# Feed-forward weights rounded and split straight from their integers, tile 0 ahead of x, and x's second half turned in a bank of its own

## The chip, the cores and the metric

The kernel runs on one core of a Trainium2 chip. The metric is the device time of one execution in microseconds, lower is better. Several executions are timed and their median is given. One further execution was taken with the hardware profiler; all rows come from that one.

## The reference

For 32 batch rows of 256 tokens with 512 features, the reference adds a gated cross attention and then a gated feed-forward layer to x, each on a layer norm of x:

```python
x = x + tanh(g_xattn) * xattn(layernorm(x), ctx, ctx, mask, Wq, Wk, Wv, Wo, bo)
n = layernorm(x)                                   # (32, 256, 512)
wg, wu, wd = (w.astype(f32) / 127 for w in (w_gate, w_up, w_down))   # int32, -127..127; hidden size 1536
x = x + tanh(g_ffn) * ((silu(n @ wg.T) * (n @ wu.T)) @ wd.T)
```

Attention has 16 heads of 32 features, rotary positions and a causal mask. The change lies in the feed-forward layer alone. Its weights come as int32.

## The kernel before, in words

The kernel has two phases, one after the other. `attention_phase` writes x after attention to a scratch tensor in DRAM. `ffn_phase` reads it back row by row.

**Numbers in two parts.** TensorE works in fp32r, which keeps fewer bits than fp32. So each operand is held as a rounded part (`_hi`, written by ScalarE with `Copy`) and the rest (`_lo`, written by VectorE as the value minus the rounded part). A product is made of hi times hi, hi times lo and lo times hi.

**Tiles.** The hidden size of 1536 is cut into 12 tiles (`HT`), counted by `k`. For each tile `gate_up` computes gate and up (into one of three PSUM banks `gu_ps`), ScalarE takes a tanh (`tanh`, L958), VectorE forms silu and the hidden values (`silu` L1052, `hidden` L1059), ScalarE rounds them (`round_hidden`, L963), VectorE splits them (`split_hidden`, L1065), and `down` multiplies them into the two banks of `down_ps` of that row. On TensorE the order within a step is `gate_up` of tile k, then `down` of tile k-2; after tiles 9 and 10 come the four transposes each of the next row's x (`transpose`, L1166).

**The first row.** In row 0 the weights are prepared while they are used. For each tile SP loads gate, up and down weights (768 KB, L901) into one of three buffers of `w_stage`. VectorE makes floats of the integers in place (`float_weights`, L1006), ScalarE rounds them to `ffn_hi` (`round_weights`, L967), VectorE subtracts to `ffn_lo` (`split_weights`, L1010). Then ScalarE squares and sums the low part (`check_weights`, L972), writing over the buffer; SP's next load into that buffer waits for this check. In the loop of row 0, step k prepares tile k+2, and on ScalarE also checks tile k+1. `gate_up` of row 0 waits for the split of its tile and uses both parts. Behind row 0 the sums are added up, a flag tells whether any low part is not zero, and TensorE branches: if all are zero, rows 1 to 31 leave out the products with the low part of the weights.

**Ahead of row 0.** x of row 0 is loaded, VectorE takes its statistics and normalises it (L1040), TensorE transposes it in two halves (`u` = 0 and 1; four 128x128 blocks each) into one bank, `ffn_tr_ps`. ScalarE rounds each half (`round_x`, L951), VectorE splits it (`split_x`, L1046). The second half's transposes wait for `split_x` of the first half, as the bank is the same. The queues in this stretch are, in order:

```python
ScalarE:  round_x(0)  round_weights(0)  round_x(1)  round_weights(1)  check_weights(0)
VectorE:  float_weights(0)  split_x(0)  split_weights(0)  split_x(1)  float_weights(1)  split_weights(1)
```

The order on every engine is the order in which the code is written; semaphores hold an instruction, and all behind it on its engine, until what it needs is there.

Of the kernel before, what the change touches and what calls it, by code (L numbers as in the profile page):

```python
# [8 lines left out]
F32 = mybir.dt.float32  # L9
F32R = mybir.dt.float32r  # L10
I32 = mybir.dt.int32
ALU = mybir.AluOpType
ACT = mybir.ActivationFunctionType
AX = mybir.AxisListType

P = 128
# [6 lines left out]
HT = HID // P  # L23
# [45 lines left out]
def each_batch(body):  # L69

    for row in range(B):
        body(Batch(row))
# [743 lines left out]
def ffn_phase(nc, x2_dram, g_ffn, w_ffn, ident, out_dram):  # L816
    with ExitStack() as ctx:
        def sb(name, shape, dt=F32):
            return ctx.enter_context(nc.sbuf_tensor(name, shape, dt))

        def pb(name):
            return ctx.enter_context(nc.psum_tensor(name, [P, 512], F32))

        def sem(name):
            return ctx.enter_context(nc.semaphore(name))
# [3 lines left out]
        w_hi = sb("ffn_hi", [P, HT, 3, D], F32R)  # L829
        w_lo = sb("ffn_lo", [P, HT, 3, D], F32R)  # L830
        w_stage = sb("w_stage", [P, 3, 3, D])
        x2 = sb("x2", [P, 2, TT, D])
        xn = sb("ffn_xn", [P, TT, D])
        xt_hi = sb("ffn_xt_hi", [P, 2, KT, S], F32R)
        xt_lo = sb("ffn_xt_lo", [P, 2, KT, S], F32R)
# [17 lines left out]
        down_ps = [[pb(f"down_ps{c}{t}") for t in range(TT)] for c in range(2)]  # L853
        gu_ps = [pb(f"gu_ps{n}") for n in range(3)]
        tr_ps = pb("ffn_tr_ps")

        consts_loaded = sem("ffn_consts_loaded")
        gate_ready = sem("ffn_gate_ready")
        gate_scaled = sem("ffn_gate_scaled")
        w_loaded = [sem(f"w_loaded{n}") for n in range(3)]  # L860
        w_float = sem("w_float")
        w_rounded = sem("w_rounded")
        w_split = sem("w_split")
        w_checked = sem("w_checked")
# [13 lines left out]
        x_split = sem("ffn_x_split")  # L878
# [64 lines left out]
        @block.scalar  # L943
        def _(act):
            act.wait_ge(consts_loaded, 32)
            nc.scalar.activation(gate[:, :], gate[:, :], ACT.Tanh).then_inc(gate_ready, 1)

            def round_x(b, u):
                if b.exists:
                    act.wait_ge(x_transposed, b.count(2, u + 1))  # L950
                    nc.scalar.activation(xt_hi[:, b.c, 2 * u:2 * u + 2, :], tr_ps[:, :].rearrange("p (k s) -> p k s", k=2),  # L951
                                         ACT.Copy).then_inc(x_rounded, 1)

            def tanh(b, k):

                act.wait_ge(silu_done, b.count(HT, k - 1))
                act.wait_ge(gu_done, b.count(HT, k + 1))
                nc.scalar.activation(th[:, k % 2, :], gu_ps[k % 3][:, 0:S], ACT.Tanh, scale=0.5 * DEQ).then_inc(tanh_done, 1)  # L958

            def round_hidden(b, k):  # L960
                act.wait_ge(down_step, b.count(HT, k - 2))
                act.wait_ge(hid_done, b.count(HT, k + 1))
                nc.scalar.activation(hid_hi[:, k % 3, :], hid[:, k % 2, :], ACT.Copy).then_inc(hid_rounded, 1)  # L963

            def round_weights(k):
                act.wait_ge(w_float, k + 1)
                nc.scalar.activation(w_hi[:, k, :, :], w_stage[:, k % 3, :, :], ACT.Copy).then_inc(w_rounded, 1)  # L967

            def check_weights(k):

                act.wait_ge(w_split, k + 1)
                nc.scalar.activation(w_stage[:, k % 3, :, :], w_lo[:, k, :, :].bitcast(F32), ACT.Square,  # L972
                                     accum_out=lo_squares[:, k:k + 1]).then_inc(w_checked, 1)

            for u in range(2):
                round_x(Batch(0), u)
                round_weights(u)
            check_weights(0)

            def body(b):  # L980
                for k in range(HT):
                    tanh(b, k)
                    if k:
                        round_hidden(b, k - 1)
                    elif (b + -1).exists:
                        round_hidden(b + -1, HT - 1)
                    if b.is_first and k + 2 < HT:
                        round_weights(k + 2)
                    if b.is_first and k + 1 < HT:
                        check_weights(k + 1)  # L990
                    if k in (9, 10):
                        round_x(b + 1, k - 9)

            each_batch(body)
            round_hidden(Batch(B - 1), HT - 1)

        @block.vector
        def _(dve):
# [2 lines left out]
            nc.vector.tensor_scalar(gate[:, :], gate[:, :], DEQ, None, ALU.mult).then_inc(gate_scaled, 1)  # L1001
            nc.vector.memset(ones[:, :], 1.0).then_inc(ones_ready, 1)

            def float_weights(k):
                dve.wait_ge(w_loaded[k % 3], 16 * (k // 3 + 1))
                nc.vector.tensor_copy(w_stage[:, k % 3, :, :], w_stage[:, k % 3, :, :].bitcast(I32)).then_inc(w_float, 1)  # L1006

            def split_weights(k):
                dve.wait_ge(w_rounded, k + 1)
                nc.vector.tensor_tensor(w_lo[:, k, :, :], w_stage[:, k % 3, :, :], w_hi[:, k, :, :].bitcast(F32),  # L1010
                                        ALU.subtract).then_inc(w_split, 1)

            def statistics(b):
# [7 lines left out]
            def statistics_there(b):  # L1021
                if b.exists:
                    dve.wait_ge(stats_ready, b.count(1, 1))
# [12 lines left out]
            def normalise(b, t):  # L1036
                if b.exists:
                    dve.wait_ge(x_transposed, b.count(2, 0))
                    dve.wait_ge(rstd_ready, b.count(1, 1))
                    nc.vector.tensor_scalar(xn[:, t, :], x2[:, b.c, t, :], moments[:, t, 0:1], rstd[:, t:t + 1],  # L1040
                                            ALU.subtract, ALU.mult).then_inc(xn_ready, 1)

            def split_x(b, u):
                if b.exists:
                    dve.wait_ge(x_rounded, b.count(2, u + 1))
                    nc.vector.tensor_tensor(xt_lo[:, b.c, 2 * u:2 * u + 2, :], tr_ps[:, :].rearrange("p (k s) -> p k s", k=2),  # L1046
                                            xt_hi[:, b.c, 2 * u:2 * u + 2, :].bitcast(F32), ALU.subtract).then_inc(x_split, 1)

            def silu(b, k):
# [27 lines left out]
            variance(first)  # L1077
            for t in range(TT):
                normalise(first, t)
            float_weights(0)  # L1080
            split_x(first, 0)
            split_weights(0)
            split_x(first, 1)
            float_weights(1)
            split_weights(1)
            dve.wait_ge(gate_scaled, 1)

            def body(b):
                for k in range(HT):
                    if k == 7:  # L1090
                        statistics_there(b + 1)
                    if k == 2 and (b + -1).exists:
                        for t in range(TT):
                            output(b + -1, t)
                    if b.is_first and k + 2 < HT:
                        float_weights(k + 2)
                    silu(b, k)
                    if k:
                        split_hidden(b, k - 1)
                    elif (b + -1).exists:  # L1100
                        split_hidden(b + -1, HT - 1)
                    hidden(b, k)
                    if b.is_first and k + 2 < HT:
                        split_weights(k + 2)
                    if k == 6:
                        statistics(b + 1)
                    if k == 7:
                        aggregate(b + 1)
                        variance(b + 1)
                    if k == 8:  # L1110
                        for t in range(TT):
                            normalise(b + 1, t)
                    if k in (9, 10):
                        split_x(b + 1, k - 9)
                if b.is_first:

                    dve.wait_ge(w_checked, HT)
                    nc.vector.reduce_sum(lo_total[:, :], lo_squares[:, :], axis=AX.X).then_inc(lo_summed, 1)
                    dve.wait_ge(lo_counted, 1)
                    nc.vector.tensor_scalar(lo_any[:, :], tr_ps[0:1, 0:1], 0.0, None, ALU.is_gt).then_inc(lo_flag, 1)  # L1120

            each_batch(body)
            last = Batch(B - 1)
# [5 lines left out]
        def _(pe):  # L1129
# [28 lines left out]
            def transpose(b, u):  # L1158
                if b.exists:
                    pe.wait_ge(xn_ready, b.count(TT, TT))  # L1160

                    pe.wait_ge(x_split, b.count(2, u))
                    for k in range(2):
                        for t in range(TT):
                            at = (k * TT + t) * P
                            last = nc.tensor.transpose(tr_ps[:, at:at + P], xn[:, t, (2 * u + k) * P:(2 * u + k + 1) * P],  # L1166
                                                       identity[:, :])
                    last.then_inc(x_transposed, 1)

# [86 lines left out]
```

## Time and profile before

| | us |
|---|---|
| median of 3 runs | 2422.27 |
| lowest and highest run | 2421.96, 2422.55 |
| the profiled execution | 2420.72 |
| its span, from its first to its last instruction | 2418.9 |
| start of `ffn_phase` in the span | about 1249.6 |
| TensorE busy in the span | 2331.7 |
| VectorE, ScalarE, GpSimd busy | 1458.7, 1158.7, 853.9 |

Times inside the rows count from the start of the span. PE is TensorE, PEld its weight loads, DVE VectorE, ACT ScalarE, POOL GpSimd, SP the engine that issues the transfers. The end of a matmul is modelled, so neighbouring matmuls overlap in the rows; the distance from start to start is what one costs.

### The profile page before, as it was taken

The page shows a single profiled execution, that of the slowest core. Times are in us where ns is not written, and L with a number is a line of the kernel's source. Part 1 is how long each engine was busy: PE and PEld are TensorE (multiplying, and loading weights), DVE is VectorE, ACT ScalarE, POOL GpSimd, SP SyncE. Part 2 cuts the span into 40 slices and gives each one's busy share as a digit, 9 for nine tenths or more (in the row PEclk, how much of TensorE's full clock was granted, in tenths as well). Part 3 has the DMA queues.
Part 4 walks back from the last instruction along what each step waited for, and adds up shares of the span by engine and source line. Part 5 has one row for each costly group of instructions (what it writes and reads, how often), then busy time and mean ns, then how long its engine had stood idle before and what let it go on. Part 6 is the DMA issues. An engine that isn't in the chain of part 4 may idle for free. (4 is left out here: it accounts for less than half of the span.)

```text
span 2418.9 us, 51286 instructions
## 1 busy us (share of the span) xinstructions
PE 2331.7 (96%) x17786; PEld 2099.4 (87%) x17786; DVE 1458.7 (60%) x4641; ACT 1158.7 (48%) x3819; POOL 853.9 (35%) x838
## 2 busy tenths in 40 slices
PE   4999999999999999999958999999999999999999
PEld 4888888888888888888747999999999999999998
DVE  3667677776666666676637555555555555555554
ACT  2666666666676676666736222222222222222222
POOL 5767767767667667677410000000000000000000
PEclk9999999999999999999979999999999999999999
DMA  5887788887888887888823100010011000100100
GB/s 156 143 156 144 142 155 142 145 157 142 149 153 142 149 147 141 156 140 148 125 90 116 36 36 22 33 36 36 18 36 36 31 23 36 36 27 27 36 36 18
DMA packets 97411, 223.52 MB, mean 92 GB/s; under 512 B 16512, under 2 KB 21120, under 8 KB 96640
## 3 DMA queue, kind: packets, MB, share of 16 engines
q1 hardware_dynamic: 97152, 220.20, 45.6%
q8 instruction: 146, 2.39, 0.5%
q14 instruction: 113, 0.93, 0.2%
HBM read 85.92 MB, written 33.55 MB: 49 GB/s over the span
## 5 line engine op out<-in xcount | busy, mean ns | idle before, releaser
L958 ACT ACTIVATE th<-gu_ps 128x256 f32<-128x256 f32 x384 | 148.0, 385 | 766.1 <-PE gu_ps L1142 766.1
L1142 PE MATMUL gu_ps<-ffn_xt_hi,ffn_hi 128*128 128x256 f32 x3072 | 500.0, 285 | 8.6 <-issue 5.2
L1142 PE MATMUL gu_ps<-ffn_xt_lo,ffn_hi 128*128 128x256 f32 x3072 | 493.0, 283 | 0.0
L1142 PEld LDWEIGHTS gu_ps<-ffn_xt_hi,ffn_hi 128*128 128x128 f32 x3072 | 444.1, 190 | 39.3 <-issue 9.6
L408 ACT ACTIVATE prob<-prob,neg_max 128x128 f32<-128x128 f32 (+1 forms) x1024 | 452.5, 445 | 20.5 <-DVE neg_max L578 20.3
L1052 DVE SCALAR_TENSOR_TENSOR silu<-th,gu_ps 128x256 f32<-128x256 f32 x384 | 161.8, 421 | 493.0 <-ACT th L958 493.0
L1142 PEld LDWEIGHTS gu_ps<-ffn_xt_lo,ffn_hi 128*128 128x128 f32 x3072 | 423.7, 191 | 0.0
L938 POOL TENSOR_TENSOR ffn_rstd<-ffn_var_eps,ffn_minus_half 128x2 f32<-128x2 f32 x32 | 22.7, 709 | 1094.1 <-DVE ffn_var_eps L1034 1094.1
L423 ACT ACTIVATE probt<-probt_ps 128x384 f32<-128x384 f32 x384 | 188.8, 492 | 350.9 <-PE probt_ps L767 348.9
L578 DVE CUSTOM_DVE_ANT_0 prob<-score_ps,mask_sb 128x128 f32<-128x128 f32 (+1 forms) x1024 | 319.6, 349 | 21.5 <-PE score_ps L752 21.2
L1154 PE MATMUL down_ps<-ffn_hi,hid_lo 128*128 128x512 f32 x768 | 304.7, 397 | 0.0
L1154 PE MATMUL down_ps<-ffn_hi,hid_hi 128*128 128x512 f32 x768 | 302.4, 394 | 0.4 <-DVE hid_lo L1065 0.4
L767 PE MATMUL probt_ps<-identity,prob 128*128 128x128 f32 x1536 | 262.1, 280 | 8.7 <-ACT probt L423 6.1
L408 ACT ACTIVATION_READ_ACCUMULATOR prob<-prob,neg_max 128x1 f32 x1024 | 194.9, 190 | 0.0
L362 POOL TENSOR_TENSOR ot_lo<-out_sb,ot_hi 128x256 fp32r<-128x256 f32 x128 | 94.3, 737 | 271.3 <-ACT ot_hi L468 271.3
L339 POOL TENSOR_TENSOR rope_sum<-rope_sum,rope_sin 128x256 f32<-128x256 f32 x256 | 184.6, 741 | 1.0 <-DVE rope_sin L530 1.0
L589 DVE COPY probt<-probt_ps 128x384 f32<-128x384 f32 x128 | 71.5, 558 | 168.8 <-PE probt_ps L767 168.8
L767 PEld LDWEIGHTS probt_ps<-identity,prob 128*128 128x128 f32 x1536 | 159.8, 141 | 11.1 <-ACT probt L423 8.1
L1065 DVE TENSOR_TENSOR hid_lo<-hid,hid_hi 128x256 fp32r<-128x256 f32 x384 | 163.1, 425 | 1.6 <-ACT hid_hi L963 0.6
L699 PE MATMUL proj_ps<-ctx_hi,wk_hi 128*128 128x256 f32 x512 | 156.6, 306 | 6.5 <-POOL ctx_lo L320 4.9
L1154 PEld LDWEIGHTS down_ps<-ffn_hi,hid_hi 128*128 128x128 f32 x768 | 146.1, 190 | 17.0 <-DVE hid_lo L1065 0.9
L1154 PEld LDWEIGHTS down_ps<-ffn_hi,hid_lo 128*128 128x128 f32 x768 | 144.2, 188 | 17.9
(103 smaller groups left out, 5131.9 us busy)
## 6 DMA issues: line engine op xcount, KB each, us to landing
k_stack<-kt_hi SPq DMA_DIRECT2D x256, 128.0 KB, 4.2
q_stack<-qt_hi SPq DMA_DIRECT2D x256, 128.0 KB, 6.0
ctx_raw<-in_ctx_t SPq DMA_DIRECT2D x32, 512.0 KB, 5.6
x_raw<-in_x SPq DMA_DIRECT2D x32, 512.0 KB, 6.7
k_stack<-kt_lo SPq DMA_DIRECT2D x128, 128.0 KB, 4.6
q_stack<-qt_lo SPq DMA_DIRECT2D x128, 128.0 KB, 6.8
x_res<-in_x SPq DMA_DIRECT2D x32, 512.0 KB, 7.0
x_scratch<-x_res SPq DMA_DIRECT2D x32, 512.0 KB, 3.1
```

The source lines that it names most:

```text
L339: last = nc.gpsimd.tensor_tensor(rope_sum[:, u, odd, :], rope_sum[:, u, odd, :], rope_sin[:, u, 1 - odd, :], ALU.add)
L362: nc.gpsimd.tensor_tensor(ot_lo[:, g, :], out_sb[:, g % 2, :], ot_hi[:, g, :].bitcast(F32), ALU.subtract).then_inc(out_split, 1)
L408: last = nc.scalar.activation(prob[:, h % 4, lo:hi], prob[:, h % 4, lo:hi], ACT.Exp, bias=neg_max[:, h % 4, t:t + 1], scale=-1.0, accum_ou ...
L423: nc.scalar.activation(probt[:, h % 8, :], probt_ps[:, 0:3 * P], ACT.Copy).then_inc(probt_copied_act, 1)
L578: last = nc.vector.tensor_tensor_reduce(out=prob[:, n, lo:hi], in0=score_ps[h % 2][:, lo:hi], in1=mask_sb[:, b.c, lo:hi], scale=-SCALE, sc ...
L699: last = nc.tensor.matmul(bank_of(name, b, u)[:, tile * S:(tile + 1) * S], wt[:, k, cols], mv[:, k, :], start=(i == 0), stop=(i == len(ste ...
L767: last = nc.tensor.transpose(probt_ps[:, k * P:(k + 1) * P], prob[:, h % 4, k * P:(k + 1) * P], identity[:, :])
L958: nc.scalar.activation(th[:, k % 2, :], gu_ps[k % 3][:, 0:S], ACT.Tanh, scale=0.5 * DEQ).then_inc(tanh_done, 1)
L1052: nc.vector.scalar_tensor_tensor(silu2[:, k % 2, :], th[:, k % 2, :], 1.0, gu_ps[k % 3][:, 0:S], ALU.add, ALU.mult).then_inc(silu_done, 1)
L1065: nc.vector.tensor_tensor(hid_lo[:, k % 3, :], hid[:, k % 2, :], hid_hi[:, k % 3, :].bitcast(F32), ALU.subtract).then_inc(hid_split, 1)
L1142: last = nc.tensor.matmul(gu_ps[k % 3][:, w * S:(w + 1) * S], weights[:, k, w, i * P:(i + 1) * P], xt[:, b.c, i, :], start=(n == 0), stop= ...
L1154: last = nc.tensor.matmul(down_ps[b.c][t][:, :], hid_part[:, k % 3, t * P:(t + 1) * P], weights[:, k, WD, :], start=(k == 0 and n == 0), s ...
```

## The change

The float copy of the weights goes: `float_weights` and its semaphore are removed, `round_weights` waits for the load itself and reads the integers, and so does `split_weights`. Ahead of row 0, ScalarE rounds tile 0 before both halves of x and tile 1 behind them; VectorE splits tile 0 before both halves of x. The second half of x of row 0 is transposed into `down_ps[1][0]`, a bank that the `down` of row 1 is the first to use, and does not wait for the split of the first half. In later rows x is turned as before.

```diff
--- before.py
+++ after.py
@@ -854,11 +854,14 @@
         gu_ps = [pb(f"gu_ps{n}") for n in range(3)]
         tr_ps = pb("ffn_tr_ps")
 
+        def turned(b, u):
+
+            return down_ps[1][0] if b.is_first and u else tr_ps
+
         consts_loaded = sem("ffn_consts_loaded")
         gate_ready = sem("ffn_gate_ready")
         gate_scaled = sem("ffn_gate_scaled")
         w_loaded = [sem(f"w_loaded{n}") for n in range(3)]
-        w_float = sem("w_float")
         w_rounded = sem("w_rounded")
         w_split = sem("w_split")
         w_checked = sem("w_checked")
@@ -948,7 +951,7 @@
             def round_x(b, u):
                 if b.exists:
                     act.wait_ge(x_transposed, b.count(2, u + 1))
-                    nc.scalar.activation(xt_hi[:, b.c, 2 * u:2 * u + 2, :], tr_ps[:, :].rearrange("p (k s) -> p k s", k=2),
+                    nc.scalar.activation(xt_hi[:, b.c, 2 * u:2 * u + 2, :], turned(b, u)[:, :].rearrange("p (k s) -> p k s", k=2),
                                          ACT.Copy).then_inc(x_rounded, 1)
 
             def tanh(b, k):
@@ -963,8 +966,8 @@
                 nc.scalar.activation(hid_hi[:, k % 3, :], hid[:, k % 2, :], ACT.Copy).then_inc(hid_rounded, 1)
 
             def round_weights(k):
-                act.wait_ge(w_float, k + 1)
-                nc.scalar.activation(w_hi[:, k, :, :], w_stage[:, k % 3, :, :], ACT.Copy).then_inc(w_rounded, 1)
+                act.wait_ge(w_loaded[k % 3], 16 * (k // 3 + 1))
+                nc.scalar.activation(w_hi[:, k, :, :], w_stage[:, k % 3, :, :].bitcast(I32), ACT.Copy).then_inc(w_rounded, 1)
 
             def check_weights(k):
 
@@ -972,9 +975,10 @@
                 nc.scalar.activation(w_stage[:, k % 3, :, :], w_lo[:, k, :, :].bitcast(F32), ACT.Square,
                                      accum_out=lo_squares[:, k:k + 1]).then_inc(w_checked, 1)
 
+            round_weights(0)
             for u in range(2):
                 round_x(Batch(0), u)
-                round_weights(u)
+            round_weights(1)
             check_weights(0)
 
             def body(b):
@@ -1001,13 +1005,9 @@
             nc.vector.tensor_scalar(gate[:, :], gate[:, :], DEQ, None, ALU.mult).then_inc(gate_scaled, 1)
             nc.vector.memset(ones[:, :], 1.0).then_inc(ones_ready, 1)
 
-            def float_weights(k):
-                dve.wait_ge(w_loaded[k % 3], 16 * (k // 3 + 1))
-                nc.vector.tensor_copy(w_stage[:, k % 3, :, :], w_stage[:, k % 3, :, :].bitcast(I32)).then_inc(w_float, 1)
-
             def split_weights(k):
                 dve.wait_ge(w_rounded, k + 1)
-                nc.vector.tensor_tensor(w_lo[:, k, :, :], w_stage[:, k % 3, :, :], w_hi[:, k, :, :].bitcast(F32),
+                nc.vector.tensor_tensor(w_lo[:, k, :, :], w_stage[:, k % 3, :, :].bitcast(I32), w_hi[:, k, :, :].bitcast(F32),
                                         ALU.subtract).then_inc(w_split, 1)
 
             def statistics(b):
@@ -1043,7 +1043,7 @@
             def split_x(b, u):
                 if b.exists:
                     dve.wait_ge(x_rounded, b.count(2, u + 1))
-                    nc.vector.tensor_tensor(xt_lo[:, b.c, 2 * u:2 * u + 2, :], tr_ps[:, :].rearrange("p (k s) -> p k s", k=2),
+                    nc.vector.tensor_tensor(xt_lo[:, b.c, 2 * u:2 * u + 2, :], turned(b, u)[:, :].rearrange("p (k s) -> p k s", k=2),
                                             xt_hi[:, b.c, 2 * u:2 * u + 2, :].bitcast(F32), ALU.subtract).then_inc(x_split, 1)
 
             def silu(b, k):
@@ -1077,11 +1077,9 @@
             variance(first)
             for t in range(TT):
                 normalise(first, t)
-            float_weights(0)
+            split_weights(0)
             split_x(first, 0)
-            split_weights(0)
             split_x(first, 1)
-            float_weights(1)
             split_weights(1)
             dve.wait_ge(gate_scaled, 1)
 
@@ -1092,8 +1090,6 @@
                     if k == 2 and (b + -1).exists:
                         for t in range(TT):
                             output(b + -1, t)
-                    if b.is_first and k + 2 < HT:
-                        float_weights(k + 2)
                     silu(b, k)
                     if k:
                         split_hidden(b, k - 1)
@@ -1159,11 +1155,12 @@
                 if b.exists:
                     pe.wait_ge(xn_ready, b.count(TT, TT))
 
-                    pe.wait_ge(x_split, b.count(2, u))
+
+                    pe.wait_ge(x_split, 0 if b.is_first else b.count(2, u))
                     for k in range(2):
                         for t in range(TT):
                             at = (k * TT + t) * P
-                            last = nc.tensor.transpose(tr_ps[:, at:at + P], xn[:, t, (2 * u + k) * P:(2 * u + k + 1) * P],
+                            last = nc.tensor.transpose(turned(b, u)[:, at:at + P], xn[:, t, (2 * u + k) * P:(2 * u + k + 1) * P],
                                                        identity[:, :])
                     last.then_inc(x_transposed, 1)
 
```

## Rows read from the trace of the kernel before

**Rows 1.** The page's table of engines: busy us, share, instructions.

```profile
PE 2331.7 (96%) x17786; PEld 2099.4 (87%) x17786; DVE 1458.7 (60%) x4641; ACT 1158.7 (48%) x3819; POOL 853.9 (35%) x838
```

**Rows 2.** Windows: stretch, us, busy (instructions) by engine, granted clock, DMA share, GB/s.

```profile
core 0: us, PE busy (x) PEld busy (x) DVE busy (x) ACT busy (x) POOL busy (x), PEclk, DMA share, GB/s
...
1237.95:1242.05 4.10, 4.09 (x10) 3.23 (x11) 0.00 (x0) 0.00 (x0) 2.22 (x1) 0.50 0.02 4
...
1264.18:1269.35 5.17, 5.17 (x24) 5.17 (x25) 3.40 (x3) 2.95 (x3) 0.00 (x0) 0.50 0.15 20
1277.70:1299.00 21.30, 21.30 (x151) 20.00 (x151) 18.50 (x27) 17.65 (x25) 0.00 (x0) 1.00 0.59 187
1299.00:1320.30 21.30, 18.93 (x131) 16.45 (x129) 16.49 (x31) 13.71 (x21) 1.26 (x1) 1.00 0.23 75
1325.28:1330.70 5.42, 5.42 (x21) 5.03 (x22) 1.13 (x3) 0.69 (x2) 0.00 (x0) 0.50 0.02 6
```

**Rows 3.** Timeline of TensorE in row 0: start, us, what, idle time before.

```profile
1273.38 0.71 PE L1142 MATMUL gu_ps<-ffn_xt_hi,ffn_hi 128*128 128x256 f32 x4 [0.93 <-DVE ffn_lo L1010]
...
1294.76 0.64 PE L1142 MATMUL gu_ps<-ffn_xt_hi,ffn_hi 128*128 128x256 f32 x4
...
1299.02 0.64 PE L1142 MATMUL gu_ps<-ffn_xt_hi,ffn_hi 128*128 128x256 f32 x4
...
1304.02 0.71 PE L1142 MATMUL gu_ps<-ffn_xt_hi,ffn_hi 128*128 128x256 f32 x4 [0.57 <-DVE ffn_lo L1010]
...
1309.38 0.66 PE L1166 MATMUL ffn_tr_ps<-ffn_identity,ffn_xn 128*128 128x128 f32 x4 [0.87 <-DVE ffn_xn L1040]
...
1314.53 0.63 PE L1166 MATMUL ffn_tr_ps<-ffn_identity,ffn_xn 128*128 128x128 f32 x4 [0.23 <-DVE ffn_xt_lo L1046]
```

**Rows 4.** Timelines of ScalarE and VectorE in row 0, two steps of the loop.

```profile
1290.88 1.49 ACT L967 ACTIVATE ffn_hi<-w_stage 128x1536 fp32r<-128x1536 f32 x1 [0.65 <-DVE w_stage L1006]
...
1295.09 1.49 ACT L967 ACTIVATE ffn_hi<-w_stage 128x1536 fp32r<-128x1536 f32 x1 [0.68 <-DVE w_stage L1006]
...
1292.40 1.76 DVE L1010 TENSOR_TENSOR ffn_lo<-w_stage,ffn_hi 128x1536 fp32r<-128x1536 f32 x1 [0.56 <-ACT ffn_hi L967]
1294.09 0.96 DVE L1006 CAST w_stage<-w_stage 128x1536 f32<-128x1536 int32 x1
...
1298.28 1.28 DVE L1017 BATCH_NORM_STATS2 ffn_stats<-x 128x6 f32<-128x512 f32 x2
```

**Rows 5.** Timeline of all engines ahead of the first gate/up matmul.

```profile
1258.41 0.95 DVE L1006 CAST w_stage<-w_stage 128x1536 f32<-128x1536 int32 x1
...
1258.60 1.08 PE L1166 MATMUL ffn_tr_ps<-ffn_identity,ffn_xn 128*128 128x128 f32 x4 [12.92 <-DVE ffn_xn L1040]
1259.72 0.60 ACT L951 ACTIVATE ffn_xt_hi<-ffn_tr_ps 128x512 fp32r<-128x512 f32 x1 [6.73 <-PE ffn_tr_ps L1166]
...
1260.35 0.69 DVE L1046 TENSOR_TENSOR ffn_xt_lo<-ffn_tr_ps,ffn_xt_hi 128x512 fp32r<-128x512 f32 x1 [0.98 <-ACT ffn_xt_hi L951]
...
1261.19 1.09 PE L1166 MATMUL ffn_tr_ps<-ffn_identity,ffn_xn 128*128 128x128 f32 x4 [1.50 <-DVE ffn_xt_lo L1046]
...
1263.40 0.68 DVE L1046 TENSOR_TENSOR ffn_xt_lo<-ffn_tr_ps,ffn_xt_hi 128x512 fp32r<-128x512 f32 x1
...
1264.18 1.19 PE L1142 MATMUL gu_ps<-ffn_xt_hi,ffn_hi 128*128 128x256 f32 x4 [1.91 <-DVE ffn_xt_lo L1046]
```

**Rows 6.** Weight loads: SP's first issue, us to landing (first load, all 12).

```profile
1250.98 0.43 SPq L901 DMA_DIRECT2D w_stage<-in_w_ffn  x1
...
w_stage<-in_w_ffn SPq DMA_DIRECT2D x1, 768.0 KB, 5.8
...
w_stage<-in_w_ffn SPq DMA_DIRECT2D x12, 768.0 KB, 4.2
```

**Rows 7.** Line 972, the check: ns min/median/max, first and last start.

```profile
L972 ACT ACTIVATE w_stage<-ffn_lo x12: 1467/1472/1477, 1266.4 to 1314.1; 128x1536 f32<-128x1536 f32 x12
L972 ACT ACTIVATION_READ_ACCUMULATOR w_stage<-ffn_lo x12: 182/186/194, 1267.7 to 1315.5; 128x1 f32 x12
```

**Rows 8.** Groups by line and form, VectorE's cast of the context: busy us, mean ns.

```profile
L552 DVE CAST ctx_hi<-ctx_raw 128x1024 fp32r<-128x1024 f32 x32 | 64.4, 2013 | 15.6 <-PE proj_ps L722 12.5 <-DMA ctx_raw<-in_ctx_t 3.1
```

## The prediction, made before the changed kernel ran

> **What bounds the kernel now.** I read the table of engines first. TensorE is busy 96% of the span [rows 1], so the question is only where TensorE still waits and whether the change reaches such a place. Every edit lies in the feed-forward phase and acts only on its first row, in which the weights are loaded, rounded and split, so next I read that row in stretches [rows 2]. From 1277.70 to 1299.00 TensorE is busy all 21.30 us: there is nothing to gain there. From 1299.00 to 1320.30 it is busy 18.93 of 21.30 us. From 1264.18 it works through 5.17 us at a granted clock of 0.50, which is 1.2 of its 2.4 GHz.
>
> The chain of waits draws the middle of this row as a loop of three steps: VectorE floats a tile, ScalarE rounds it, VectorE splits it, and then the next tile is floated. It is tempting to read the whole loop as the bound. The stretch above says otherwise, and so do TensorE's own instructions: the gate/up matmuls of neighbouring tiles begin at 1294.76 and 1299.02, 4.26 us apart with no idle time between [rows 3], while the loop turns in 4.21 us (roundings at 1290.88 and 1295.09) [rows 4]. The two are level by chance. Cutting the loop short therefore buys nothing for the tiles in the middle, and two things are left: the start of the row and the places where TensorE has idle time in it.
>
> **The start of the row.** The steps before the first gate/up matmul stand in [rows 5]. The four transposes of x's first half begin at 1258.60; ScalarE rounds them at 1259.72 and VectorE subtracts at 1260.35. Only then, at 1261.19, do the transposes of the second half begin, since they share the bank. When they are rounded, VectorE is in the split of tile 0, which is queued between x's two halves, and subtracts at 1263.40 only. The first gate/up matmul starts at 1264.18, 0.78 us behind that.
>
> After the change the second four transposes follow the first at once. The first four kept ScalarE waiting from 1258.60 to 1259.72, that is 1.12 us; another 1.07 us (four starts 0.27 us apart, 1.08 us busy for four in [rows 5]) brings the second half to 1260.79. ScalarE is free by then (its first rounding of x runs 0.60 us from 1259.72). It rounds until 1261.40, VectorE subtracts from 1261.42, and with the same 0.78 us the first matmul starts at 1262.20 instead of 1264.18: **1.98 us earlier.**
>
> What must be out of the way for it: the rounding and the split of tile 0, which both now stand ahead of x in their queues. On ScalarE the first rounding waits for tile 0's load, issued at 1250.98 and landing 5.8 us later, at 1256.8 [rows 6]; 1.49 us of rounding [rows 4] end at 1258.3, while x's first half reaches ScalarE at 1259.70, so 1.4 us of cover remain. Were the load later than that cover, x's rounding and all behind it would wait for it by the excess. On VectorE the split starts when the normalisation is over, where the cast stood (1258.41) [rows 5], and takes 1.76 us with 1.69 to the next instruction [rows 4]: free at 1260.10, before x's first half is rounded at 1260.32. The cast itself, 0.95 us, goes from the start and nothing waits for its going.
>
> **Tile 2.** Here an idle stretch of 0.93 us stands before the third gate/up group at 1273.38 [rows 3]. I looked for the reason and find that it stays. ScalarE takes the tanh of tile 0 ahead of the rounding of tile 2, in both kernels, and that tanh needs the first gate/up group complete. From there rounding, split and matmul follow one another as before; the cast of tile 2 was done while ScalarE waited. So this gap is carried along, 1.98 us earlier, and not closed.
>
> **Tiles 9 to 11.** Counting from the steady period: the group at 1299.02 plus 4.26 would put tile 9 at 1303.28; it starts at 1304.02, so 0.74 us late. The idle time shown ahead of it is 0.57, so 0.17 us of each stop hide in the modelled end of the matmul before. With that, 0.87 us of idle time ahead of the transposes at 1309.38 are 1.04 us, and 0.23 ahead of those at 1314.53 are 0.40 [rows 3]. Together 2.18 us. The releasers name the split of weights, the normalised x and the split of x, all on VectorE. What pushed VectorE behind is the next row's statistics, 1.28 us from 1298.28, with the cast queued behind them [rows 4]: the loop of 4.21 us had no room, so each extra instruction went straight into it.
>
> Without the cast the loop is open. ScalarE's period of 4.21 us holds 0.68 us of idle time, so its own work is 3.53 us a tile; VectorE's holds 0.56 idle and up to 0.95 of cast, leaving 2.7 to 2.8 us, and 4.0 to 4.1 with the statistics [rows 4]. Both are under TensorE's 4.26. The load of tile k+3 waits for the check of tile k and takes 4.2 us [rows 6]. That check follows the rounding of tile k+1, and the rounding of tile k+3 is two steps of 4.26 us behind that: 8.52 less 1.49 of rounding [rows 4] and 1.47 + 0.19 of check [rows 7] leaves 5.37 us, so the load stays covered by 1.2 us. The check of tile 0 moves forward with its split, so the load of tile 3 is issued earlier; no other DMA is moved, and GpSimd's queue is untouched. I take the whole 2.18 us as regained, with 0 as its other end if something keeps VectorE late.
>
> Everything behind the last gate/up group of the row (tanh, the total of the low parts, the flag, the branch) hangs on that group and moves with it unchanged.
>
> **What integers cost.** No row shows ScalarE reading int32, nor VectorE doing so in a two-input instruction. For VectorE the cast reads 1536 integers in 0.95 us [rows 5], so delivering them is quicker than the 1.76 us of the split that is to use them; I take 1.76. For ScalarE I take the 1.49 us of the same rounding from float [rows 4], and that is the lower end too. The upper end is the slowest conversion in the trace: 1024 elements in 2.01 us on VectorE [rows 8], which for 1536 would be 3.02 us, 1.53 more. ScalarE has 4.26 - 3.53 = 0.73 us a tile to spare, so up to that the price is nothing. By the Trainium skill, Vector Engine (DVE) Microarchitecture Reference, section 5.2, whose streams are uint32 and int32 unless stated, a two-source VectorE instruction takes about 1.04 ns a column plus 75 ns and ScalarE 0.83 ns plus 98 ns, which makes an estimate of 1.68 and 1.38 us for these two and a sum with no term for integers.
>
> **The sum.** 1.98 + 2.18 = 4.16, taken as 4.2 us; between 2.0 (nothing regained at the end) and 5.4 (the clock, below). The profiled execution took 2420.72 us for a span of 2418.9; less 4.2 that is 2416.5. The median of the runs is 2422.27, 1.55 above the profiled one, so the forecast is **2418.1 us**, 0.17% less. About 0.2%, 4.84 us or a time of 2417.4, is what a measurement of this kernel can tell from no change.
>
> **Rivals.** *The clock comes back sooner.* TensorE's half-clock stretches at its restarts were 4.10 us after 1237.95, 5.17 after 1264.18 and 5.42 after 1325.28 [rows 2]: so not a fixed length. The start of the row and the restart behind the branch both move, by different amounts. If both stretches became 4.10, the time at half clock would shrink by 1.07 and 1.32 us, and half of that is saved: 0.54 + 0.66 = 1.2 us, 2416.9 us in all. For it: in the first stretch the transposes now stand together and the gap before the matmuls is 1.4 us where it was 1.9. Against it: two of three stretches are above 5 us. The Trainium skill, TensorE: Matmul & The Clock Gate, Part 1, has it that the slow clock is the default and activity releases it at a moment that varies from run to run; the trace's unequal stretches agree.
>
> *The gaps at the end of the row stay.* If VectorE is late for another reason, only the start is gained, 2422.27 - 1.98 = 2420.3 us. For it: with the statistics VectorE's step is 4.0 to 4.1 of 4.26 us. Against it: that is one step, and the two steps after it have the smaller load again.
>
> *ScalarE reads integers slowly.* This one ends on the other side. Rounding 1.53 us dearer makes ScalarE 5.06 us a tile, 0.80 over TensorE, for the nine tiles 3 to 11: 7.2 us lost against 4.2 gained, 2425.3 us. It decides from 1.2 us of extra cost per rounding on (0.73 of cover and 4.2 / 9 = 0.47). Against it: in the cast, VectorE reads the same integers without a price that shows.
>
> *The change does not do what it says.* If the start is held by tile 0's load or split after all and nothing else moves, the time is 2422.3.
>
> **How the numbers follow.** The sum 0.46, with its own range 2416.9 to 2419.3; the clock 0.36, at 2415.6 to 2417.5; the gaps stay 0.10; slow integers 0.06; no effect or a mishap 0.02. Faster by more than 0.2% takes 0.34 of the clock's share and 0.14 of the sum's: 0.48. Within 0.2%: 0.32 of the sum, 0.02 of the clock, the gaps, half of the integers: 0.47. Slower: 0.05. The range takes in the case in which the gaps stay and most of the clock's case: 2415.6 to 2420.6.
>
> **What would show it.** Right: the first gate/up matmul 3.6 us behind the first transposes, not 5.6; 4.26 us from tile to tile through to the row's end, with no idle time at tiles 9 to 11; the idle stretch before the third group still about 0.9 us; rounding 1.49 and split 1.76 us. Wrong: a rounding over 2.2 us, idle time of TensorE that names the split, a rounding waiting for its load, or half-clock stretches well off 5 us.

## The result, and the profile after

| | kernel before | changed kernel |
|---|---|---|
| first timing, median of 6 runs each | 2421.57 | 2414.09 |
| ratio | | 0.9969, 95% interval 0.9957 to 0.9981 |
| its second timing: ratio | | 0.9977, interval 0.9967 to 0.9987 |
| all timed runs of the study without the single ones, median (lowest to highest) | 2420.66 of 56 (2417.27 to 2425.31) | 2414.46 of 15 (2410.92 to 2417.51) |
| profiled execution, its span | 2420.72, 2418.9 | 2415.12, 2413.3 |

The change is faster by 6.2 us in the medians, 0.26%. The forecast was 2418.1 with a range from 2415.6 on, so the time lies below the range. The table of engines answers to [rows 1]; TensorE's share has gone from 96.4 to 96.6% (the line rounds it) and VectorE has lost the 12 casts, about 10 us:

```profile
PE 2331.2 (97%) x17786; PEld 2098.7 (87%) x17786; DVE 1448.3 (60%) x4629; ACT 1159.4 (48%) x3819; POOL 851.0 (35%) x838
```

The timeline of the changed kernel ahead of the first gate/up matmul, which answers to [rows 5]:

```profile
1257.11 1.48 ACT L970 ACTIVATE ffn_hi<-w_stage 128x1536 fp32r<-128x1536 int32 x1 [3.55 <-DMA w_stage<-in_w_ffn]
...
1258.82 1.75 DVE L1010 TENSOR_TENSOR ffn_lo<-w_stage,ffn_hi 128x1536 fp32r<-128x1536 int32 x1
...
1259.01 1.09 PE L1163 MATMUL ffn_tr_ps<-ffn_identity,ffn_xn 128*128 128x128 f32 x4 [13.02 <-DVE ffn_xn L1040]
...
1259.89 1.06 PE L1163 MATMUL down_ps<-ffn_identity,ffn_xn 128*128 128x128 f32 x4
1260.14 0.60 ACT L954 ACTIVATE ffn_xt_hi<-ffn_tr_ps 128x512 fp32r<-128x512 f32 x1 [1.55 <-PE ffn_tr_ps L1163]
1260.77 0.69 DVE L1046 TENSOR_TENSOR ffn_xt_lo<-ffn_tr_ps,ffn_xt_hi 128x512 fp32r<-128x512 f32 x1 [0.19 <-ACT ffn_xt_hi L954]
1260.99 0.60 ACT L954 ACTIVATE ffn_xt_hi<-down_ps 128x512 fp32r<-128x512 f32 x1 [0.26 <-PE down_ps L1163]
...
1261.62 0.69 DVE L1046 TENSOR_TENSOR ffn_xt_lo<-down_ps,ffn_xt_hi 128x512 fp32r<-128x512 f32 x1 [0.16 <-ACT ffn_xt_hi L954]
...
1262.41 1.20 PE L1138 MATMUL gu_ps<-ffn_xt_hi,ffn_hi 128*128 128x256 f32 x4 [1.46 <-DVE ffn_xt_lo L1046]
```

From the first transposes (1259.01) to the first gate/up matmul (1262.41) it is 3.40 us, where [rows 5] have 5.58. Tile 0 was rounded by 1258.6, 1.5 us before x reached ScalarE, and its split was over when x's first half came: neither stood in the way. TensorE's timeline in row 0, which answers to [rows 3]:

```profile
1271.25 0.71 PE L1138 MATMUL gu_ps<-ffn_xt_hi,ffn_hi 128*128 128x256 f32 x4 [0.92 <-DVE ffn_lo L1010]
...
1301.14 0.64 PE L1138 MATMUL gu_ps<-ffn_xt_hi,ffn_hi 128*128 128x256 f32 x4
...
1305.40 0.60 PE L1163 MATMUL ffn_tr_ps<-ffn_identity,ffn_xn 128*128 128x128 f32 x4
1305.76 0.72 PE L1138 MATMUL gu_ps<-ffn_xt_hi,ffn_hi 128*128 128x256 f32 x4
...
1310.10 0.60 PE L1163 MATMUL ffn_tr_ps<-ffn_identity,ffn_xn 128*128 128x128 f32 x4
1310.46 0.71 PE L1138 MATMUL gu_ps<-ffn_xt_hi,ffn_hi 128*128 128x256 f32 x4
```

The stop before the third group is still there, 0.92 us; those at tiles 9 to 11 are gone (no idle time is shown in these rows, where [rows 3] have 0.57, 0.87 and 0.23). The two lines that now read integers, with ns min/median/max, answer to the roundings and splits of [rows 4]:

```profile
L970 ACT ACTIVATE ffn_hi<-w_stage x12: 1474/1478/1482, 1257.1 to 1304.9; 128x1536 fp32r<-128x1536 int32 x12
```

```profile
L1010 DVE TENSOR_TENSOR ffn_lo<-w_stage,ffn_hi x12: 1752/1758/1760, 1258.8 to 1306.4; 128x1536 fp32r<-128x1536 int32 x12
```

Integers cost nothing more on either engine: 1.48 us against 1.49, and 1.76 against 1.76. And the two half-clock stretches, as windows; the second row's window also holds the end of its stretch, hence a granted clock of 0.60, the mean of some 3.9 us at 0.50 and the rest at 1.00:

```profile
1262.41:1266.70 4.29, 4.29 (x20) 4.29 (x21) 1.76 (x1) 2.01 (x3) 0.00 (x0) 0.50 0.31 83
...
1320.89:1325.80 4.91, 4.91 (x23) 4.68 (x23) 0.64 (x2) 0.69 (x2) 0.00 (x0) 0.60 0.03 7
```

In [rows 2] these were 5.17 and 5.42 us. Both are shorter in this trace.

### The profile page after: what moved, and what is told of

The parts are those of the page before. It is cut to its first block and busy times, and to the rows that moved or that the text cites. A ratio compares the mean times of both kernels' runs of the same rounds, so it can differ in the third digit from the quotient of the medians.

```text
span 2413.3 us, 51274 instructions
## 1 busy us (share of the span) xinstructions
PE 2331.2 (97%) x17786; PEld 2098.7 (87%) x17786; DVE 1448.3 (60%) x4629; ACT 1159.4 (48%) x3819; POOL 851.0 (35%) x838
```

## The experiments

Every trace can be cut at the same events, so the feed-forward phase of each kernel stands in one table (us, worked out from start times in the timelines): **first** is the moment of x's first transposes, which the code ahead of the change decides; **a** from there to the first gate/up matmul; **b** to the first tanh (the first group, most of it at half clock); **c** to the tanh of tile 11 (the rest of row 0); **d** to the restart behind the branch; **e** to the tanh of tile 2 in row 1 (the second half-clock stretch lies in it); **f** to the end of the span.

| trace | first | a | b | c | d | e | f | a to f |
|---|---|---|---|---|---|---|---|---|
| before | 1258.60 | 5.58 | 5.50 | 48.45 | 7.15 | 10.40 | 1083.22 | 1160.30 |
| before_again | 1259.90 | 5.58 | 5.56 | 48.41 | 6.92 | 9.17 | 1083.26 | 1158.90 |
| before_third | 1257.94 | 5.59 | 5.55 | 48.42 | 7.07 | 10.54 | 1082.79 | 1159.96 |
| after | 1259.01 | 3.40 | 5.15 | 46.10 | 7.23 | 9.68 | 1082.73 | 1154.29 |
| after_again | 1256.82 | 3.40 | 4.66 | 46.12 | 6.70 | 9.62 | 1083.18 | 1153.68 |
| after_third | 1260.97 | 3.41 | 5.13 | 46.11 | 6.69 | 9.91 | 1082.78 | 1154.03 |
| ints_only | 1259.17 | 5.59 | 5.56 | 46.10 | 7.00 | 10.22 | 1083.16 | 1157.63 |
| start_only | 1259.35 | 3.40 | 5.11 | 48.43 | 6.77 | 10.37 | 1083.17 | 1157.25 |
| order_only | 1256.92 | 5.14 | 4.48 | 46.12 | 7.24 | 9.28 | 1083.12 | 1155.38 |
| bank_only | 1259.46 | 5.59 | 5.56 | 46.12 | 6.97 | 10.19 | 1083.21 | 1157.64 |
| before_warm | 1256.51 | 5.30 | 5.52 | 48.42 | 7.56 | 7.92 | 1083.17 | 1157.89 |
| keep_warm | 1261.31 | 2.91 | 4.69 | 46.12 | 7.09 | 7.91 | 1082.77 | 1151.49 |
| tile2_warm | 1259.72 | 2.91 | 4.57 | 45.16 | 7.17 | 7.92 | 1082.75 | 1150.48 |
| tile2_warm_more | 1258.35 | 2.91 | 3.21 | 45.03 | 7.00 | 7.92 | 1082.78 | 1148.85 |

**The changed kernel again.** No edit.

> The changed kernel once more, unchanged. Theory A (the gain is the earlier start, the idle time regained at tiles 9 to 11 and little else; what went beyond it in the first timing is scatter of the clock in places that the change does not touch): 4.5 to 5.5 us under the kernel before, and a spread of some 4 us over the runs. Theory B (the clock comes back sooner at both restarts because they are earlier): 7 to 8 us under it, with half-clock stretches of about 4 us after the start and after the branch in the trace, as in the first trace (4.3 and about 4.5).

Measured: 2414.62 us in the median (2412.30 to 2417.51), ratio 0.9977, interval 0.9967 to 0.9987: some 5.6 us, between the two theories and nearer to A. Its half-clock stretches are short again (b 4.66, e 9.62).

**One part at a time.** `ints_only` restores the order and the bank ahead of row 0:

```diff
-            round_weights(0)
             for u in range(2):
                 round_x(Batch(0), u)
-            round_weights(1)
+                round_weights(u)
...
-            split_weights(0)
             split_x(first, 0)
+            split_weights(0)
             split_x(first, 1)
...
-            return down_ps[1][0] if b.is_first and u else tr_ps
+            return tr_ps
...
-                    pe.wait_ge(x_split, 0 if b.is_first else b.count(2, u))
+                    pe.wait_ge(x_split, b.count(2, u))
```

> The float copy goes, but the order ahead of the first row and the shared bank are those of the kernel before. Both theories: first gate/up matmul 5.6 us behind the first transposes as before, no idle time of TensorE at tiles 9 to 11, so about 2.2 us from the last gate/up group on. A: 2.2 us under the kernel before. B: anything from 2 to 5, by where the restarts fall.

`start_only` keeps order and bank, and brings the cast back for tiles 2 to 11:

```diff
+                if k < 2:
+                    act.wait_ge(w_loaded[k % 3], 16 * (k // 3 + 1))
+                    staged = w_stage[:, k % 3, :, :].bitcast(I32)
+                else:
+                    act.wait_ge(w_float, k - 1)
+                    staged = w_stage[:, k % 3, :, :]
...
+                    if b.is_first and k + 2 < HT:
+                        float_weights(k + 2)
                     silu(b, k)
```

> The order and the second bank of the changed kernel, with tiles 0 and 1 taken from integers, but the float copy stays for tiles 2 to 11 in the loop of the first row. First gate/up matmul 3.4 us behind the first transposes, idle time at tiles 9 to 11 as before (about 2 us). A: 2.0 to 2.4 us under the kernel before. B: 2 to 5.

Measured: 2418.59 us and 0.9989 (0.9980 to 0.9998) for `ints_only`, 2417.14 and 0.9987 (0.9978 to 0.9996) for `start_only`. TensorE's timelines show the parts apart. In `ints_only` the first group waits as before, and the late transposes carry no idle time:

```profile
1264.76 1.19 PE L1137 MATMUL gu_ps<-ffn_xt_hi,ffn_hi 128*128 128x256 f32 x4 [1.91 <-DVE ffn_xt_lo L1045]
...
1308.17 0.60 PE L1162 MATMUL ffn_tr_ps<-ffn_identity,ffn_xn 128*128 128x128 f32 x4
...
1312.86 0.60 PE L1162 MATMUL ffn_tr_ps<-ffn_identity,ffn_xn 128*128 128x128 f32 x4
```

In `start_only` the first group starts after 3.40 us, and the three stops are back, almost to the hundredth:

```profile
1302.18 0.71 PE L1151 MATMUL gu_ps<-ffn_xt_hi,ffn_hi 128*128 128x256 f32 x4 [0.56 <-DVE ffn_lo L1021]
...
1307.54 0.66 PE L1176 MATMUL ffn_tr_ps<-ffn_identity,ffn_xn 128*128 128x128 f32 x4 [0.88 <-DVE ffn_xn L1051]
...
1312.70 0.63 PE L1176 MATMUL ffn_tr_ps<-ffn_identity,ffn_xn 128*128 128x128 f32 x4 [0.24 <-DVE ffn_xt_lo L1057]
```

So the two parts are independent: column c falls by 2.3 us wherever the cast is gone from the loop and nowhere else, column a by 2.2 us wherever order and bank are there together.

**Which edit makes the start.** `order_only` is the changed kernel with only the last two edits of `ints_only`'s diff: the bank is given up, the order stays. `bank_only` has only the first two: the order is given up, the bank stays.

> The changed kernel with x's second half turned in the first half's bank again, so behind its split. The order of the queues and the integers stay. First gate/up matmul 4.9 to 5.1 us behind the first transposes (3.4 in the changed kernel, 5.6 before): the bank is worth 1.5 us or more of the start and the order some 0.5.

> The changed kernel with the queues of ScalarE and VectorE ahead of the first row in the order of the kernel before; the second bank and the integers stay. The second half of x is turned early, but its rounding stands behind the rounding of tile 0 and its split behind the split of tile 0: first gate/up matmul 5.2 to 5.6 us behind the first transposes, so the bank alone gives next to nothing.

Measured: 5.14 us, a little over what was expected, and 5.59 us in column a; the single runs took 2414.13 and 2418.85 us. The bank alone gives nothing, the order alone 0.44, both 2.18. `order_only` also has the shortest b of the kernels without extra work, 4.48 us; its first group begins after 1.46 us without work on TensorE:

```profile
1262.06 1.19 PE L1138 MATMUL gu_ps<-ffn_xt_hi,ffn_hi 128*128 128x256 f32 x4 [1.46 <-issue]
```

In `bank_only` the transposes are early, and the split of tile 0 then stands where the transposes' wait stood:

```profile
1262.59 1.76 DVE L1009 TENSOR_TENSOR ffn_lo<-w_stage,ffn_hi 128x1536 fp32r<-128x1536 int32 x1 [0.68 <-ACT ffn_hi L970]
...
1264.26 0.68 DVE L1045 TENSOR_TENSOR ffn_xt_lo<-down_ps,ffn_xt_hi 128x512 fp32r<-128x512 f32 x1
...
1265.05 1.20 PE L1137 MATMUL gu_ps<-ffn_xt_hi,ffn_hi 128*128 128x256 f32 x4 [3.65 <-DVE ffn_xt_lo L1045]
```

**Taking the clock out.** `keep_warm` adds work to the changed kernel while TensorE waits; `before_warm` adds the same to the kernel before.

```diff
+            for n in range(22):
+                nc.tensor.transpose(gu_ps[2][:, 0:P], identity[:, :], identity[:, :])
             for u in range(2):
                 transpose(Batch(0), u)
...
+            for n in range(20):
+                nc.tensor.matmul(gu_ps[0][:, :], w_hi[:, 0, WG, 0:P], w_hi[:, 0, WD, :], start=True, stop=True)
             pe.wait_ge(lo_flag, 1)
```

> The changed kernel with 22 extra transposes of the identity into a free bank while TensorE waits for x, and 20 extra matmuls of 512 columns behind the flag's matmul; their results are used by nothing. If half-clock stretches are what the two restarts still cost, each of the two (4.3 and 4.5 us long) goes or gets short and gives back up to half its length: up to 2.1 + 2.2, so 2409.5 to 2412 where the changed kernel has 2414, and less scatter between runs. If the transposes come too late or the branch waits for the extra matmuls, nothing or a loss of 1 to 3 us.

> The kernel before with the same extra transposes and matmuls as in keep_warm; nothing uses their results. With no half-clock stretch in either kernel, what is left between this one and keep_warm is the change without the clock. Theory A (4.2 us of the change's gain is the start and tiles 9 to 11, the rest is the clock at the two restarts): from the first transposes to the tanh of tile 11, keep_warm's 53.7 us and 57.8 to 58.2 here, and no other difference of the feed-forward phase over 0.5 us; 4 to 5.5 us under the kernel before. Theory C (the change gains 6 us without the clock too, for instance in later rows): 60 us here or a difference of 6 in the phase.

Measured: `keep_warm` 2413.09 us, 0.9967 (0.9955 to 0.9979), above the 2409.5 to 2412 expected; `before_warm` 2417.00, 0.9983 (0.9974 to 0.9993), without one of its 11 runs, which took 9949.01 us for a reason that is not known. Behind the branch it worked in both: column e is 7.91 and 7.92. At the start it worked in part. x's transposes ran at full clock (column a of `keep_warm` is 2.91 instead of 3.40), but TensorE's timeline of `keep_warm` has the first group begin at full clock and fall back to half after one microsecond (four matmuls take 0.85 us instead of 0.48, start to start); the last row is the restart, at full clock:

```profile
1264.22 0.71 PE L1138 MATMUL gu_ps<-ffn_xt_hi,ffn_hi 128*128 128x256 f32 x4 [1.82 <-DVE ffn_xt_lo L1046]
1264.77 0.66 PE L1138 MATMUL gu_ps<-ffn_xt_lo,ffn_hi 128*128 128x256 f32 x4
1265.24 1.04 PE L1138 MATMUL gu_ps<-ffn_xt_hi,ffn_lo 128*128 128x256 f32 x4
...
1266.08 1.05 PE L1138 MATMUL gu_ps<-ffn_xt_hi,ffn_hi 128*128 128x256 f32 x4
...
1322.12 0.71 PE L1138 MATMUL gu_ps<-ffn_xt_hi,ffn_hi 128*128 128x256 f32 x4 [0.33 <-issue]
```

So `before_warm` did not do what it was built for: a to c are 59.24 us against the 57.8 to 58.2 that A expected, chiefly because b stayed at 5.52. In its trace the granted clock was 1.00 from 1257.60 to 1258.80, 0.61 on average while TensorE waited from 1259.80 to 1261.80, and 0.50 over the whole first group. What it does show is that a and c differ from `keep_warm` by 4.69 us and e by nothing once the second stretch is gone. By the medians of their runs the two kernels are only 3.9 us apart, by the phase, in one trace each, 6.4; what makes up that difference is not shown.

**More traces of the same kernels.** No edit.

> The kernel before, unchanged, for its trace. Theory A: 5.6 us from the first transposes to the first gate/up matmul and 48.4 from the first tanh to that of tile 11, as in the first trace; the two stretches with the clock in them (first gate/up matmul to first tanh, 5.5; restart to the tanh of tile 2 of row 1, 10.4) and the moment of the first transposes (1258.6) scatter by a microsecond and by several. Theory B: the two stretches are again at 5.4 to 5.6 and 10.2 to 10.6, longer than in every trace of the changed kernel.

> As before_again: A lets the two clock stretches scatter (4.4 to 5.6 and 9.3 to 10.6), B has them at 5.4 to 5.6 and 10.2 to 10.6.

> The changed kernel for its trace. Both: 3.4 us from the first transposes to the first gate/up matmul, 46.1 from the first tanh to that of tile 11. A: the clock stretches scatter as in the kernel before (4.4 to 5.6, 9.3 to 10.6). B: 4.6 to 5.2 and 9.6 to 9.7 again.

Single runs of 2420.58, 2419.70 and 2416.78 us. Column e goes to A: 9.17 in a trace of the kernel before is shorter than any of the changed kernel. Column b goes to B: 5.50 to 5.56 in every kernel whose first group begins 5.3 us or more behind the transposes, 4.5 to 5.2 in the others (3.21 with the extra transposes below). TensorE's timeline of `before_again` shows what a b of 5.56 is: all of the first group at half clock, and the next one begins so too, its first four matmuls together taking 0.66 us from start to start, between 0.48 at full clock and 0.85 at half:

```profile
1265.48 1.19 PE L1142 MATMUL gu_ps<-ffn_xt_hi,ffn_hi 128*128 128x256 f32 x4 [1.91 <-DVE ffn_xt_lo L1046]
...
1270.74 0.82 PE L1142 MATMUL gu_ps<-ffn_xt_hi,ffn_hi 128*128 128x256 f32 x4
1271.40 0.64 PE L1142 MATMUL gu_ps<-ffn_xt_lo,ffn_hi 128*128 128x256 f32 x4
...
1274.74 0.71 PE L1142 MATMUL gu_ps<-ffn_xt_hi,ffn_hi 128*128 128x256 f32 x4 [0.79 <-DVE ffn_lo L1010]
```

The part in the second group costs nothing: it comes out of the stop before the third, 0.79 us here where [rows 3] have 0.93.

**A faster version.** `tile2_warm` is `keep_warm` with the rounding and split of tile 2 moved out of the loop, on ScalarE behind tile 0's check and on VectorE behind tile 1's split; `tile2_warm_more` raises the 22 transposes to 30 and puts 9 between x's transposes and the first group.

```diff
             round_weights(1)
             check_weights(0)
+            round_weights(2)
...
             split_weights(1)
+            split_weights(2)
...
-                    if b.is_first and k + 2 < HT:
+                    if b.is_first and 0 < k < HT - 2:
                         split_weights(k + 2)
```

> The kernel keep_warm with the rounding and the split of tile 2 ahead of the first tanh, in the part before the loop. The idle stretch of 0.92 us before the third gate/up group goes: 52.7 us from the first transposes to the tanh of tile 11 where keep_warm has 53.7. If instead the split of tile 2 holds back the first silu and with it tile 1's down, idle time comes up at tile 3 or 4. 2411 to 2412.5 us.

> tile2_warm with 30 instead of 22 extra transposes ahead of x's and 9 more between x's transposes and the first gate/up group, where TensorE is idle for 1.8 us and the clock fell again in the group in the trace before. If idle time ahead of the group is what lets the clock fall: 3.1 to 3.3 us from the first gate/up matmul to the first tanh (4.6 in tile2_warm), the rest as there, so 1.4 us less. If it falls all the same: 4.5 to 5.6, and no gain. Late transposes would show as more than 3.0 us from the first transposes of x to the group.

Measured: 2411.82 us, 0.9963 (0.9949 to 0.9976), and 2410.50 us, 0.9961 (0.9947 to 0.9974). Column c fell by 0.96 with tile 2 early. b fell to 3.21 with the gap filled and eight more transposes ahead of x's; no run has one of these without the other. The timeline of `tile2_warm_more`, with the extra transposes in it, has the whole first group at full clock:

```profile
1252.62 4.95 PE L1181 MATMUL gu_ps<-ffn_identity 128*128 128x128 f32 x30 [7.19 <-DMA ffn_gate<-in_g_ffn]
...
1259.28 1.15 PE L1185 MATMUL gu_ps<-ffn_identity 128*128 128x128 f32 x9
1261.26 0.71 PE L1140 MATMUL gu_ps<-ffn_xt_hi,ffn_hi 128*128 128x256 f32 x4 [0.84 <-issue]
1261.81 0.64 PE L1140 MATMUL gu_ps<-ffn_xt_lo,ffn_hi 128*128 128x256 f32 x4
```

It is the fastest of the study, some 4 us under the changed kernel by the medians and 5.2 by the phase (1148.85 against 1154.0); the intervals of the two ratios overlap, so the size is better read from the traces.

## Why the prediction was wrong, point by point

Three traces of each kernel give the gain of the phase: 1159.72 less 1154.00, 5.72 us. By columns: a 2.18, b 0.56, c 2.32, d 0.17, e 0.30, f 0.19. The sum on record was 4.2.

- **The start, 1.98 us: measured 2.18.** The mechanism held, with the cover as worked out. The size was 0.2 us short in one term. The second four transposes followed 0.88 us behind the first, not 1.07: their starts are 0.22 us apart at half clock, and the 1.08 us busy that the prediction took for four starts holds the modelled end of the last. So their rounding began 1.98 us behind the first transposes and not 2.19.
- **Tile 2's stop stays: right,** 0.92 us; the cause given was right too, as taking tile 2's rounding and split out from behind the first tanh removed it.
- **Tiles 9 to 11, 2.18 us: measured 2.32,** and no time was lost to the loads, to VectorE's step with the statistics or to ScalarE. The middle of the row gained nothing, 4.26 us a tile before and after.
- **Integers cost nothing: right.** The rows have 1.48 and 1.76 us. The estimate by section 5.2 of the Trainium skill's Vector Engine (DVE) Microarchitecture Reference, 1.38 and 1.68 us with no term for integers, is borne out to 0.1 us.
- **One step that failed: the clock, put at nothing in the sum.** It gave 0.56 us at the start and 0.30 at the restart on average. The rival had it at 1.2 with a chance of 0.36. I took the traces' lengths as scatter; at the start it is not, and only the restart behaves so, where 0.30 is less than the traces of one kernel differ by. What makes the first stretch shorter is open. The prediction had two arguments for the rival. The transposes standing together are not it: `order_only` has x's halves apart as before and the shortest b of all without extra work, `bank_only` has them together and a b of 5.56. The shorter gap ahead of the group remains: without extra work it is 1.46 us in every kernel with a b of 4.5 to 5.2, and 1.91 or 3.65 in every one with 5.50 or more. But the new order of the queues divides the kernels in the same way, and no run without extra work changes the gap alone, so that the gap is the cause is not shown.
- **The other step that failed, and the larger: the base.** The sum of 4.2 was taken from the profiled 2420.72 to give 2416.5, and then 1.55 us were put on top because the three runs had a median of 2422.27. Over 56 runs the median is 2420.66. The three lay high together; why is not shown. Against 2414.46 the miss of 3.6 us is 1.6 of this, 0.3 of the sizes in a and c, 0.9 of the clock, and some 0.8 of d, f and chance.
- **Where the runs scatter.** The first transposes fall at 1256.8 to 1261.0 us over the ten traces without extra work on TensorE, behind an attention phase that is the same in all of them; what varies there is not shown. The changed kernel and the kernel before each spread over 6 to 8 us, and a range 5 us wide, drawn from three runs 0.6 us apart, did not allow for a base that is off. The changed kernel's two medians, 2414.09 and 2414.62, lie 1.5 and 1.0 us below the range, so the miss is not the chance of one timing.

## What to carry to other kernels

Before a loop on the chain of waits is shortened, compare its period with what the busiest engine needs per step: here they were 4.21 and 4.26 us, and the gain lay only where the loop was disturbed and where it began. Two edits can be worth 0 and 0.44 us alone and together 2.2 us, when each removes one of two waits that end at nearly the same time. Make a small sum against the profiled execution, and learn the scatter of the runs before it is carried to their median; an event in the trace that everything passes is the better ruler.

## What the runs showed of the hardware

Filling TensorE's idle time brought the clock up: in `keep_warm` the granted clock was 0.50 over the first 1.9 us of the 22 extra transposes and 1.00 from 1258.60 to 1259.70. Where TensorE was left idle again it fell: behind 1.82 us without work ahead of the group it was 1.00 for the first microsecond of the group and 0.50 for the next 3.4. In `tile2_warm_more`, where 9 transposes cut this gap to 0.84 us and 30 instead of 22 stand ahead of x, the clock was 1.00 over the whole group.

Behind the branch, 20 matmuls of 512 columns kept the clock at 1.00 through a wait of 5 us, where the idle TensorE of the changed kernel had 0.50 from 1318.00 to 1320.80. They brought column e, which is 9.2 to 10.5 us without them, to 7.9. In the changed kernel they did not make the wait longer (d 7.0 to 7.2 with them, 6.7 to 7.2 without); in the kernel before, d is 7.56 with them and 6.9 to 7.2 without, in one trace, so that they are free there is not shown. The Trainium skill, TensorE: Matmul & The Clock Gate, Part 1, has half speed as the default that activity releases; these rows agree.
